# A two-buffer gather ring: the first four of seven tiles handed back early

**Profiler page.** One profiled execution on the slowest core, in us unless ns is written; L12 is line 12 of the kernel. 1 busy time (PEld: TensorE's weight loads), 2 busy tenths in 40 slices (PEclk: granted clock), 3 DMA queues, 4 the chain that ended last, 5 costly groups with the idle time before them and its releaser, 6 DMA issues.

```text
span 2318.7 us, 51414 instructions
## 1 busy us (share of the span) xinstructions
PE 1911.2 (82%) x16790; PEld 1378.1 (59%) x16790; DVE 1393.9 (60%) x4852; ACT 949.2 (41%) x2520; POOL 1652.6 (71%) x1693
## 2 busy tenths in 40 slices
PE   4007988889889998857989899999989999898777
PEld 4004665666556665545666666666667666666555
DVE  9796655555465555434656566666666566665544
ACT  6673444444344444312434343434434344343323
POOL 7747777767777777777777777777777777777760
PEclk9999999999999999978999999999999999999989
DMA  9796666666666665655656565566566666665650
GB/s 317 262 370 205 195 187 177 190 182 189 179 174 187 190 186 167 186 167 161 177 170 174 171 178 172 163 174 180 167 173 172 174 173 178 173 173 171 174 162 15
DMA packets 186395, 425.38 MB, mean 183 GB/s; under 512 B 36323, under 2 KB 102926, under 8 KB 186110
## 3 DMA queue, kind: packets, MB, share of 16 engines
q0 software_dynamic: 107072, 331.26, 49.9%
q1 hardware_dynamic: 79038, 90.56, 12.0%
HBM read 380.41 MB, written 41.28 MB: 182 GB/s over the span
## 4 chain that ended last, share of the span: by engine, by line
POOL 40%; PE 23%; issue 19%; DMA 9%; DVE 6%; ACT 1%; SPq 1%; DVEq 0%; POOLq 0%; ACTq 0%
POOL G L295 40%; DMA G<-table,sidx 6%; PE bank L314 5%; PE bank L469 4%; PE bank L782 4%; DMA table<-G 2%; PE bank L650 1%; SPq L1073 1%; PE bank L405 1%; PE bank L515 1%; PE bank L901 1%; PE bank L933 1%; DMA zT<-in_x 1%; PE bank L908 1%; PE bank L771 1%
## 5 line engine op out<-in xcount | busy, mean ns | idle before, releaser
L295 POOL DMA_INDIRECT G<-table,sidx x1591 | 1541.7, 969 | 561.6 <-issue 517.0
L314 PE MATMUL bank<-oh,G 128*128 128x64 bf16 x9546 | 346.9, 200 | 223.4 <-DMA G<-table,sidx 208.5
L314 PEld LDWEIGHTS bank<-oh,G 128*128 128x128 bf16 x9546 | 327.2, 102 | 270.6 <-issue 139.6
L469 PE MATMUL bank<-wkv,arena 128*128 128x512 f32 x784 | 371.2, 618 | 0.0
L782 PE MATMUL bank<-arena,w 128*128 128x256 f32 x1176 | 290.6, 400 | 0.0
L782 PEld LDWEIGHTS bank<-arena,w 128*128 128x128 f32 x1176 | 231.0, 200 | 57.9 <-issue 24.8
L469 PEld LDWEIGHTS bank<-wkv,arena 128*128 128x128 f32 x784 | 150.9, 204 | 151.5 <-issue 151.5
L791 ACT ACTIVATE arena<-bank,hb 128x256 f32<-128x256 f32 x294 | 122.9, 469 | 274.0 <-PE bank L782 273.8
L495 DVE TENSOR_REDUCE arena<-arena 128x16 f32<-128x1024 f32 x98 | 119.4, 1218 | 178.4 <-ACT arena L480 178.4
L650 PE MATMUL bank<-mp,arena 128*128 128x512 f32 x392 | 188.8, 605 | 0.0
L301 DVE TENSOR_TENSOR oh<-dloc,iota_w 128x448 bf16<-128x448 bf16 x228 | 141.3, 620 | 11.7 <-issue 11.6
(11 more groups left out here) (261 smaller groups left out, 3020.7 us busy)
## 6 DMA issues: line engine op xcount, KB each, us to landing
G<-table,sidx POOLq DMA_INDIRECT x1591
arena<-in_x SPq DMA_DIRECT2D x194, 128.0 KB, 3.3
table<-G SPq DMA_DIRECT2D x49, 384.0 KB, 5.1
out_rows<-arena SPq DMA_DIRECT2D x97, 128.0 KB
zT<-in_x SPq DMA_DIRECT2D x13, 896.0 KB, 14.4
arena<-stash SPq DMA_DIRECT2D x10, 896.0 KB, 5.9
stash<-w POOLq DMA_DIRECT2D x23, 384.0 KB, 5.9
arena<-srow SPq DMA_DIRECT2D x10, 448.0 KB, 4.6
```

Of the source, the lines that this page charges most:

```text
L295: pool.indirect_dma_start(G[:, s * K + j, :], None, table, bass.IndirectOffsetOnAxis(ap=sidx[:, n:n + 1], axis=0)).then_inc(S[f"gat{s}"], 16)
L314: last = nc.tensor.matmul(AGG[s][:, c, :], G[:, s * K + j, o_:o_ + P], oh[:, s, j, :], start=(j == 0 and part == 0 and c == 0), stop=(j == ...
L469: last = nc.tensor.matmul(pb[bank][:, :], ttk[:, s, c, :], wkv[:, c, half * INNER:(half + 1) * INNER], start=(c == 0), stop=(c == 1))
```

**Starting point.**

| what | before |
|---|---|
| time, median of 3 runs | 2327.52 us (2324.06 to 2329.95) |
| profiled execution | 2320.91 us, span 2318.7 us |
| granted TensorE clock | 0.953 |
| busy: PE, POOL, DVE, ACT | 82%, 71%, 60%, 41% |
| instruction queue q8 | 149 packets, 2.44 MB |
| instruction queue q14 | 136 packets, 1.11 MB |
| chain that ended last | POOL 40%, PE 23%, issue 19%, DMA 9%, DVE 6% |

**Reference program.**

```python
xn = layernorm(x)
H = l2_normalize_rows(xn); XW = H @ W_gcn
norm = dinv[src] * dinv[dst]                       # dinv = rsqrt(degree)
z_local = segment_sum(XW[src] * norm[:, None], dst) + b_gcn
z_global = beta / n * (H @ (H.T @ H) @ W_V)
x = x + l2_normalize_rows(relu(z_local + z_global)) + linear_attention(xn)
x = x + shared_mlp(layernorm(x)) + top2_of_4_experts(layernorm(x))
```

**Change tried.** One more semaphore, `half`, is posted by PE after the 24 matmuls of a group's first four tiles. POOL waits for it, instead of for the end of group g-2, before the first four gathers of group g, and waits for the end of group g-2 before the fifth. PE still waits for all seven tiles before it reads the first. `stand` is an increment of a semaphore by POOL that nothing waits for.

```diff
+HALF = 4
...
-            wait(pool, S["agg"], g - 1)
+            wait(pool, S["half"], g - 1)
             stand(pool)
             for j in range(k):
+                if j == HALF:
+                    wait(pool, S["agg"], g - 1)
+                    stand(pool)
                 n = (g + NS) * K + j
...
+                if j == HALF - 1:
+                    last.then_inc(S["half"], 1)
             last.then_inc(S["agg"], 1)
```

**Forecast.** The prediction took POOL's gathers to bound the kernel. About 8 us less from its stalls, with 2 to 5 us back for instruction loads, made 3 to 6 us less: 2323.5 us, range 2315 to 2332.

**Effect.** New time over old: 0.9978, so close to no change.

| | before | after |
|---|---|---|
| median | 2327.80 us (12 runs, 2324.06 to 2332.86) | 2323.46 us (12 runs, 2318.99 to 2331.47) |
| ratio | 1 | 0.9978 (0.9968 to 0.9989) |
| profiled execution | 2320.91 us, span 2318.7 us | 2318.99 us, span 2316.8 us |
| granted TensorE clock | 0.953 | 0.955 |

The ratio is 5.1 us less (0.0022 x 2327.8), with an interval of 2.6 to 7.4 us. The changed lines stand some rows lower in the program: L295 became L299, L314 became L318.

The account below looks back on a forecast made before the run.

Parts of the forecast that it names:

- What bounds the kernel: From first gather to last, POOL: 1591 gathers of 0.95 us behind 0.30 us gaps, 1989 of 2084 us.
- the way that the prediction named to a slower kernel: First stage bound by PE, stall gain lost, instruction-load idles up by three (7 us): 2335 us; slower by over 0.3%, chance 0.09.
- The main cause: POOL's idles ended by PE's read, most in the first stage: the change shortens them, about 8 us in all.
- The size of one stall's cut: At POOL's stalls on PE's read: the first 24 of 42 matmuls end 18/42 of 1.39 us, or 0.60 us, earlier.
- The 1.39 us of the row: PE's read of a group, 42 matmuls: the time of which the prediction took 18/42 as the cut.
- The price of the extra instructions: In POOL's instruction stream, grown by perhaps a tenth: one or two more periodic idles at 2.4 us, 2 to 5 us back.
- the pair itself shows no cost: Wait and increment that begin a group on POOL: no visible time, as their gap is 0.30 us too.
- The gross gain: POOL's idles: eleven stalls at 0.60 us, two at 0.44 and 0.59 us, two unattributed of 0.37 us: about 8 us.
- the net: Whole kernel: 3 to 6 us less, 2323.5 us, a change within 0.3% (chance 0.66).

**Why the prediction was right, and which of its steps were not.**

**What bounds the kernel: right.** The prediction said that POOL, which issues 1591 gathers of 0.95 us with gaps of 0.30 us, sets the pace, and that what its idles lose reaches the end. With the buffer's first tile handed back 1.05 us earlier than before (by the timeline) the kernel took 2309.49 us against 2322.43 us, 14.9 us less by its ratio of 0.9936. The fifteen idles that PE's read ends in the trace of before, each cut by at most 1.19 us, come to 14 us, which lies in the interval of the measured gain (11.4 to 18.3 us). With that release in the first stage alone it was 9.8 us less (6.0 to 13.2), where the ten idles there come to 9.7 us. So the way that the prediction named to a slower kernel, that PE is the bound in the first stage and eats the gain, doesn't hold.

**The main cause: shown.** The kernel is 5.1 us faster (ratio 0.9978, 0.9968 to 0.9989) because POOL may refill a buffer before PE has read all of it, which shortens the stalls that PE's read ends. With the semaphore, PE's post and the extra wait all kept, but the first gather made to wait for the whole read again, the ratio was 0.9999 (0.9988 to 1.0011). Time follows the size of the head start. With six, four and one tiles handed back early, the gather began 2.01, 1.66 and 1.13 us after PE's first matmul of the read, against 2.18 us before, and the time fell by 1.2, 5.1 (4.2 when measured again) and 14.9 us. The first of these alone can't be told from zero.

**The size of one stall's cut: a little too large.** The prediction took it as 18/42 of a read of 1.39 us, 0.60 us. The timeline shows 0.52 us: the gather began 1.66 us after PE's first matmul of the read, against 2.18 us before. The 1.39 us of the row hold the whole duration of the last matmul, 0.19 us, beside the pace: the 42 matmuls begin 0.029 us apart, so 18 of them are 0.52 us (and 36 are 1.05 us, as measured with one tile).

**The price of the extra instructions: wrong.** The prediction took POOL's idles of some 2.7 us, which come every 146 us, for loads of its instructions, and charged the extra pair of wait and increment with one or two more of them, 2 to 5 us. There are fourteen in both traces, 112 gathers apart in each. With a pair before every gather of a group, 1363 more instructions than before, they still stood before the same fourteen gathers, and the ratio was 0.9998 (0.9983 to 1.0013). That leaves at most 3.0 us for 1363 pairs, so 0.5 us for the 227 of the change, in place of 2 to 5 us. That the pair itself shows no cost was right. Nor do the loads fit in time: in eight of the fourteen idles of before, and in the half us ahead of each, no packet of an instruction queue began.

**The gross gain: too high, so the net came out right by luck.** The prediction promised 8 us from the idles, or 7.4 us with 0.52 us for each stall, and took 2 to 5 us off for instruction loads. Two measurements of the change gave 5.1 us (2.6 to 7.4) and 4.2 us (1.2 to 7.0), which leaves little room for the whole 8. So some 3 us of the promised gain did not arrive, near the sum charged for the instruction loads, which weren't the reason. Two errors cancelled.

**Where these 3 us went: open.** Counting only what is over 0.30 us in each, the stalls were 21.7, 25.5 and 26.1 us in one execution each of the three kernels without the earlier release, 12.8 and 15.0 us in two of the change, and 9.4 us with one tile. So the stalls did shrink, by more than the time did with four tiles, and by about as much as the time did with one tile. The list of stalls also differs from execution to execution, so a sum over one trace is itself a sample. In the first stage the two traces of the change show 2.0 and 4.9 us more in gathers lengthened past 1.0 us than the trace of before (11.7 and 14.6 against 9.7 us). That could be a chance of timing, as gathers that begin just behind VectorE's one-hot comparison are lengthened. But of the long gathers of that stage 36 and 46 began while the comparison ran, against 32 to 38 in the other six traces, so only the second trace stands out; and over the whole kernel the long gathers add 36.1 and 36.6 us, within the 33.0 to 37.1 us of the kernels without the release. No run shifted VectorE's work alone, and this cause is not shown.

**What to carry to other kernels.**

Where an engine that paces the kernel stalls on a buffer, measure the time from the reader's first instruction to the refill in the timeline: that span is what an earlier release can cut, stall by stall, and only for the stalls that exist (fifteen in 228 groups here, so 5 us, not 228 times 0.5 us). Hand back the smallest part that the refill needs first: one tile of seven gave 14.9 us, four tiles 5.1 us. Nothing is lost by it here, since the second gather starts 1.25 us after the first, 2.38 us after the read began, and the end of the read releases POOL at 2.18 us. A wait that is already met and a semaphore increment showed no cost beside gathers of 0.95 us (at most 2 ns a pair, by 1363 of them); count such a pair as a cost only if a run with many more of them shows one.

**What the runs showed of the hardware that was not expected.**

**The 2.7 us idle goes by gathers.** It comes before gather 114 and then every 112 gathers of 128 rows, in all eight traces, with up to 1363 more instructions between them. What it is stays open.

**A gather is lengthened when VectorE's one-hot comparison began just before it.** The comparison (0.62 us, two inputs from SBUF) and a gather in the timeline of the changed kernel:

```profile
578.76 0.95 POOL L299 DMA_INDIRECT G<-table,sidx  x1 [0.30 <-issue]
579.92 0.62 DVE L305 TENSOR_TENSOR oh<-dloc,iota_w 128x448 bf16<-128x448 bf16 x1
580.01 1.35 POOL L299 DMA_INDIRECT G<-table,sidx  x1 [0.30 <-issue]
581.67 0.95 POOL L299 DMA_INDIRECT G<-table,sidx  x1 [0.30 <-issue]
```

The gather that begins 0.09 us after the comparison takes 1.35 us, its neighbours 0.95 us. Over the eight traces, gathers that began 0.1 to 0.3 us after the comparison did were all longer than 1.0 us, 363 of 363, with a mean near 1.25 us. Where the comparison began 0.1 to 0.5 us after the gather, 8 of 544 were. This points to the beginning of a gather as what the comparison holds up.

The Trainium skill, SBUF — State Buffer, section Who interferes with whom, says that a VectorE instruction with two SBUF inputs contends with a GpSimd instruction that reads SBUF; the trace agrees, with about 0.3 us for a gather, which reads its row numbers from SBUF. The same section infers that such an instruction doesn't hold up the generation of DMA descriptors, since that needs only the write side of the port. An indirect gather was held up all the same; which of its parts waited, the reading of the row numbers or the generation, no run here separates.
